# A state-space stage in another order, the second bias of an 8-expert mixture at its end, and unread matrix products in TensorE's waits

**Trace summary.** How to read it: one execution, slowest core, us unless ns; L and a number is a source line. 1 busy time by engine, 2 the same in 40 slices (tenths; PEclk the granted TensorE clock), 3 DMA queues, 4 the chain that set the end, 5 groups by cost and what they waited for, 6 DMA issues and landing times.

```text
span 2188.2 us, 34357 instructions
## 1 busy us (share of the span) xinstructions
PE 1954.2 (89%) x11619; PEld 1541.0 (70%) x11629; DVE 1097.8 (50%) x2037; ACT 777.7 (36%) x2860; POOL 459.8 (21%) x502
## 2 busy tenths in 40 slices
PE   7999987987989976997999989999879976788998
PEld 6999975645665654555899879889769963555675
DVE  4444546765236756563666544444431125785444
ACT  2222225664126753222555522222213322562222
POOL 0111122123001101111344301101012210211773
PEclk9999998996999988998999999999869986798999
DMA  9000000000020000103000030000035536000333
GB/s 310 1 0 0 0 13 33 1 1 0 0 99 1 1 1 29 43 14 154 1 0 0 0 154 1 0 0 1 19 123 190 176 116 202 4 1 22 95 104 123
DMA packets 38327, 111.39 MB, mean 51 GB/s; under 512 B 7214, under 2 KB 20726, under 8 KB 32118
## 3 DMA queue, kind: packets, MB, share of 16 engines
q1 hardware_dynamic: 31494, 91.54, 12.1%
q0 software_dynamic: 6720, 18.36, 2.6%
HBM read 97.56 MB, written 12.32 MB: 50 GB/s over the span
## 4 chain that ended last, share of the span: by engine, by line
PE 78%; DVE 10%; issue 5%; ACT 4%; DMA 1%; POOL 1%; DVEq 0%; SPq 0%; ACTq 0%; POOLq 0%
PE bank L420 13%; PE bank L474 8%; PE bank L429 5%; PE bank L1419 5%; PE bank L465 4%; PE bank L1572 4%; PE bank L442 4%; PE bank L1583 4%; PE bank L689 3%; PE bank L1919 3%; PE bank L1323 3%; PE bank L1398 3%; PE bank L748 2%; ACT work L873 2%; PE bank L381 2%
## 5 line engine op out<-in xcount | busy, mean ns | idle before, releaser
L374 POOL TENSOR_TENSOR work<-work,small 128x512 f32<-128x512 f32 x98 | 102.0, 1041 | 638.7 <-DVE small L368 638.7
L420 PE MATMUL bank<-work,arena_a 128*128 128x256 f32 x1024 | 233.3, 381 | 2.4 <-issue 1.8
L420 PEld LDWEIGHTS bank<-work,arena_a 128*128 128x128 f32 x1024 | 195.4, 191 | 29.9 <-issue 2.1
L873 ACT ACTIVATE work<-bank,small 128x128 f32<-128x128 f32 x512 | 180.1, 382 | 69.7 <-DVE small L700 69.6
L602 ACT ACTIVATE work<-bank 128x512 f32<-128x512 f32 x96 | 57.3, 597 | 396.2 <-PE bank L465 396.2
L362 ACT ACTIVATE work<-bank,small 128x128 f32<-128x128 f32 x392 | 138.8, 366 | 161.8 <-DVE small L355 161.8
L689 PE MATMUL bank<-ident,work 128*128 128x128 f32 x768 | 109.6, 289 | 25.8 <-ACT work L873 11.5
L700 DVE TENSOR_REDUCE small<-bank 128x8 f32<-128x1024 f32 (+1 forms) x96 | 117.2, 1222 | 25.2 <-PE bank L748 22.6
L474 PE MATMUL bank<-arena_a,work 128*128 128x256 f32 x512 | 125.6, 389 | 1.4 <-ACT work L602 1.4
L689 PEld LDWEIGHTS bank<-ident,work 128*128 128x128 f32 x768 | 89.6, 148 | 50.7 <-ACT work L987 23.8
L429 PE MATMUL bank<-arena_a,work 128*128 128x256 f32 x512 | 121.1, 379 | 0.0
(11 more groups left out here) (352 smaller groups left out, 3856.4 us busy)
## 6 DMA issues: line engine op xcount, KB each, us to landing
arena_a<-in_fc SPq DMA_DIRECT2D x23, 1028.0 KB, 5.0
arena_b<-in_fc SPq DMA_DIRECT2D x8, 1024.0 KB, 12.6
arena_a<-pairs SPq DMA_DIRECT2D x24, 256.0 KB, 5.3
arena_a<-in_w13e SPq DMA_DIRECT2D x4, 1408.0 KB
arena_a<-in_codes SPq DMA_DIRECT2D x8, 384.0 KB, 3.1
arena_a<-in_scales SPq DMA_DIRECT2D x8, 384.0 KB, 3.7
arena_b<-in_w2e SPq DMA_DIRECT2D x2, 1408.0 KB
arena_a<-in_wq SPq DMA_DIRECT2D x4, 512.0 KB, 10.6
```

Of the source, the lines that this page charges most:

```text
L374: pool.tensor_tensor(probs, probs, rsum[:, r, 0:nh].unsqueeze(2).to_broadcast([P, nh, w]), ALU.mult).then_inc(probs_ready.sem, 1)
L420: last = pe.matmul(PJ[n][:, j * nt:(j + 1) * nt], w[:, k, h * P:(h + 1) * P], v[:, k, :], start=(k == 0), stop=(k == DC - 1))
L873: last = act.activation(PRP[u % 2][:, j * P:(j + 1) * P], SCP[u % 2][:, j * P:(j + 1) * P], ACT.Exp, bias=nmaxp[u % 2][:, j:j + 1], scale=1.0,
```

**Timings so far.**

| what | value |
| --- | --- |
| time, median of 3 runs | 2189.98 us (2186.18 to 2193.6) |
| profiled execution, its own time | 2190.37 us |
| its span in the trace | 2188.2 us |
| mean granted TensorE clock | 0.936 |
| TensorE busy (matmul) | 1954.2 us, 89% of the span |
| VectorE busy | 1097.8 us, 50% |
| ScalarE busy | 777.7 us, 36% |
| GpSimd busy | 459.8 us, 21% |
| chain that ended last, by engine | PE 78%, DVE 10%, issue 5%, ACT 4% |

**Task.**

```python
def _L2_ffn_ref(x, gate_w, gate_b, fc1_w, fc1_b, fc2_w, fc2_b, alpha):   # stage 8: E = 8, K = 2, F = 1024
    logits = xf @ gate_w + gate_b
    top_val, top_idx = jax.lax.top_k(logits, K)
    gate_score = jax.nn.softmax(top_val, axis=-1)
    onehot = jax.nn.one_hot(top_idx, E, dtype=xf.dtype)
    comb = jnp.einsum('tk,tke->et', gate_score, onehot) * alpha[:, None]
    def body(acc, p):
        w1, b1, w2, b2, w = p
        h = jax.nn.gelu(xf @ w1 + b1, approximate=False)
        y = h @ w2 + b2
        return (acc + y * w[:, None], None)
...
def _L3_attn_ref(x, Wxproj, Winproj, Woutproj, conv_w, conv_b, A_log, D):   # stage 9: S = 64 states
    x_conv = _causal_depthwise_conv(x, conv_w, conv_b)          # 4 taps
    ssm_params = jnp.einsum('bld,pd->blp', x, Wxproj)
    Bmat = ssm_params[..., :S]
    Cmat = ssm_params[..., S:2 * S]
    delta = jax.nn.softplus(ssm_params[..., 2 * S:])
    A = -jnp.exp(A_log)
    deltaA = jnp.exp(A[None, None, :] * delta)
    x_state = jnp.einsum('bld,sd->bls', x_conv, Winproj)
    Bu = delta * Bmat * x_state
    _, h = lax.associative_scan(combine, (deltaA, Bu), axis=1)   # h_t = deltaA_t * h_(t-1) + Bu_t
    h_mod = Cmat * h
    return jnp.einsum('bls,ds->bld', h_mod, Woutproj) + D[None, None, :] * x_conv
```

**Change tried.** Stage 8: the turn of the coefficients moves behind the first tile's upper product and its copy behind the second tile's turn; the bias products and their addition to `x` move behind the last tile, into other banks. `pe_keep_clock` issues products of the context (`ctxT`, float32, 512 columns) into a bank, and nobody reads them: three when TensorE enters stage 8, two behind the router's product, five behind the prefix sums, three behind the lists of slots. Stage 9: delta's projection comes first, VectorE does one tap, the start of softplus, the other two taps and the skip scaling while ScalarE does exponential and logarithm; the skip path is transposed into banks of its own ahead of the scan's result and added to `x` by pairs of sequences; the state's output products follow by pairs, each half when its half of the product with C is ready; the statistics for stage 10 are taken pair by pair here. Helpers' counts of semaphores follow.

```diff
@@ -267,7 +268,7 @@
             for t in range(n):
                 dve.bn_stats(bn[:, b + t, :], x[:, b + t, :]).then_inc(dve_own, V.up())
 
-        takes_stats = (0, 1, 3, 6, 7, 8, 10)
+        takes_stats = (0, 1, 3, 6, 7, 8, 9, 10)
 
         def norm_bank(s, q):
             return psum[q if s in (1, 3) else 3 + q]
@@ -314,6 +315,10 @@
                         act.activation(xnT[:, :, bass.ds(b * P, P)],
                                        norm_bank(s, q)[:, 0:DM].rearrange("p (c t) -> p c t", c=DC),
                                        ACT.Copy).then_inc(xnt_done.sem, 1)
+
+        def pe_keep_clock(bank, n):
+            for _ in range(n):
+                pe.matmul(bank[:, :], ctxT[:, 0, 0:P], ctxT[:, 1, 0:512], start=True, stop=True, skip_group_check=True)
 
         def pe_norm(s, step=1):
...
@@ -1507,7 +1512,7 @@
         xdT = [work[:, 5696 + 256 * r:5696 + 256 * (r + 1)] for r in range(2)]
         hT = [work[:, 6208 + 1024 * r:6208 + 1024 * (r + 1)] for r in range(2)]
         yb = [work[:, 8256 + 256 * r:8256 + 256 * (r + 1)] for r in range(3)]
-        bias_banks, turn_banks, upper_banks, lower_banks = psum[3:7], (psum[0], psum[7]), psum[1:5], psum[5:7]
+        bias_banks, turn_banks, upper_banks, lower_banks = psum[1:5], (psum[0], psum[7]), psum[1:5], psum[5:7]
 
         def pe_norm_rows(s):
             for b in range(B):
@@ -1533,13 +1538,18 @@
 
         def pe_dispatch():
             pe_route(8, gatew8)
+            pe_keep_clock(psum[1], 2)
             pe.wait_ge(picked_ready, 1)
             pe_prefix(r8, psum[6], upper16, ones16).then_inc(prefix_ready, 1)
+            pe_keep_clock(psum[1], 5)
             pe.wait_ge(placed_ready, 1)
             pe_slot_lists(r8, psum[7]).then_inc(slots_ready, 1)
+            pe_keep_clock(psum[1], 3)
+
+        def pe_turn_coefs():
             pe.wait_ge(coefs_ready, 1)
             for b in range(B):
-                last = pe.transpose(psum[1 + b // 4][0:8, (b % 4) * P:(b % 4 + 1) * P], dense8[:, b, :], ident[:, :])
+                last = pe.transpose(psum[5 + b // 4][0:8, (b % 4) * P:(b % 4 + 1) * P], dense8[:, b, :], ident[:, :])
             last.then_inc(coefs_turned, 1)
 
         def pe_bias():
@@ -1562,8 +1572,6 @@
                 w = rows_(up_ring[i % 3], 0, 2, 1024)
                 pe.wait_ge(turned_copied, i + 1)
                 pe.wait_ge(up_loaded[i % 3], 16 * (i // 3 + 1))
-                if i == 1:
-                    pe.wait_ge(bias_added, 1)
                 for f in range(8):
                     if i >= 2 and f % 4 == 0:
                         pe.wait_ge(gelu_ready, 8 * (i - 2) + f + 4)
@@ -1578,6 +1586,8 @@
             def lower(i, e):
                 if i >= 2:
                     pe.wait_ge(lower_copied, i - 1)
+                else:
+                    pe.wait_ge(coefs_copied, 1)
                 for f in range(8):
                     pe.wait_ge(gelu_ready, 8 * i + f + 1)
                     last = pe.matmul(lower_banks[i % 2][:, 0:DM], hT[i % 2][:, f * P:(f + 1) * P],
@@ -1591,11 +1601,13 @@
                     turn(i + 1)
                 upper(i)
                 if i == 0:
+                    pe_turn_coefs()
                     pe.wait_ge(loaded["fc2"], 16 * 8)
                 else:
                     lower(i - 1, e)
                 e = pe.value_load(r8.expert_of[0:1, i:i + 1], min_val=0, max_val=7)
             lower(NT8 - 1, e)
+            pe_bias()
...
@@ -1729,10 +1741,11 @@
                               ).then_inc(dve_own, V.up())
             own()
             dve.tensor_tensor(dense8, r8.chosen_place[:, 0, :, :], r8.chosen_place[:, 1, :, :], ALU.add).then_inc(coefs_ready, 1)
+        def dve_copy_coefs():
             dve.wait_ge(coefs_turned, 1)
             for h in range(2):
-                dve.tensor_copy(coefT8[:, h * 512:(h + 1) * 512], psum[1 + h][0:8, :]).then_inc(dve_own, V.up())
-            own()
+                dve.tensor_copy(coefT8[:, h * 512:(h + 1) * 512], psum[5 + h][0:8, :]).then_inc(dve_own, V.up())
+            dve.wait_ge(dve_own, V.now())
             dve.sem_inc(coefs_copied, 1)
 
         def dve_experts():
@@ -1749,19 +1762,20 @@
                 dve.tensor_copy(yb[i % 3], lower_banks[i % 2][:, 0:DM]).then_inc(lower_copied, 1)
 
             turned(0)
+            for i in range(NT8):
+                if i + 1 < NT8:
+                    turned(i + 1)
+                if i:
+                    lowered(i - 1)
+                else:
+                    dve_copy_coefs()
+            lowered(NT8 - 1)
             dve.wait_ge(bias_ready, 1)
             for q in range(4):
                 pair_ = x[:, 2 * q:2 * q + 2, :]
                 dve.tensor_tensor(pair_, pair_, bias_banks[q][:, :].rearrange("p (t n) -> p t n", t=2), ALU.add
                                   ).then_inc(dve_own, V.up())
             dve.wait_ge(dve_own, V.now())
-            dve.sem_inc(bias_added, 1)
-            for i in range(NT8):
-                if i + 1 < NT8:
-                    turned(i + 1)
-                if i:
-                    lowered(i - 1)
-            lowered(NT8 - 1)
             for q in range(4):
                 dve.wait_ge(back_loaded[q], 32)
...
@@ -2223,6 +2237,7 @@
         wC = rows_(arena_a, 14528, 2, 64)
         wD = rows_(arena_a, 14656, 2, 64)
         wIn = rows_(arena_a, 14784, 2, 64)
+        skip_banks, scan_banks = (psum[4], psum[5], psum[0], psum[1]), (psum[6], psum[7], psum[2], psum[3])
         wOut = arena_a[0:64, 14912:15168]
         cw = small[:, 544:552].rearrange("p (c k) -> p c k", c=DC)
         cbias = small[:, 552:554]
@@ -2231,55 +2246,75 @@
         nega = small[0:64, 557:558]
 
         def dve_scan():
+            def own():
+                dve.wait_ge(dve_own, V.now())
+
             dve.wait_ge(loaded["w9"], 16 * 9)
             dve.wait_ge(xnt_done.sem, xnt_done.at(B))
             xk = [xnT[:, k, :].rearrange("p (b t) -> p b t", b=B) for k in range(DC)]
+
+            def tap(d):
+                for k in range(DC):
+                    dve.scalar_tensor_tensor(xc[k][:, :, d:P], xk[k][:, :, 0:P - d], cw[:, k, 3 - d:4 - d],
+                                             xc[k][:, :, d:P], ALU.mult, ALU.add).then_inc(dve_own, V.up())
+
             for k in range(DC):
                 dve.tensor_scalar(xc[k], xk[k], cw[:, k, 3:4], cbias[:, k:k + 1], ALU.mult,
                                   ALU.add).then_inc(dve_own, V.up())
-            for d in range(1, 4):
-                dve.wait_ge(dve_own, V.now())
-                for k in range(DC):
-                    dve.scalar_tensor_tensor(xc[k][:, :, d:P], xk[k][:, :, 0:P - d], cw[:, k, 3 - d:4 - d],
-                                             xc[k][:, :, d:P], ALU.mult, ALU.add).then_inc(dve_own, V.up())
-            dve.wait_ge(dve_own, V.now())
-            dve.sem_inc(aux3_ready.sem, 1)
-            for k in range(DC):
-                dve.tensor_scalar(dx[:, k, :], xc[k].rearrange("p b t -> p (b t)"), dskip[:, k:k + 1], None,
-                                  ALU.mult).then_inc(dve_own, V.up())
-
-            dve.wait_ge(aux_ready.sem, aux_ready.at(3))
+            own()
+            tap(1)
+            dve.wait_ge(aux_ready.sem, aux_ready.at(1))
             for i in range(2):
                 half = slice(i * 512, (i + 1) * 512)
                 dve.tensor_scalar(sp_[:, half], psum[4 + i][0:64, :], 0.0, None, ALU.max).then_inc(dve_own, V.up())
                 dve.tensor_scalar(sn_[:, half], psum[4 + i][0:64, :], 0.0, None, ALU.min).then_inc(dve_own, V.up())
-            dve.wait_ge(dve_own, V.now())
+            own()
             dve.tensor_tensor(sn_, sn_, sp_, ALU.subtract).then_inc(aux4_ready.sem, 1)
+            for d in (2, 3):
+                tap(d)
+                own()
+            dve.sem_inc(aux3_ready.sem, 1)
+            for k in range(DC):
+                last = dve.tensor_scalar(dx[:, k, :], xc[k].rearrange("p b t -> p (b t)"), dskip[:, k:k + 1], None, ALU.mult)
+            last.then_inc(skip_scaled, 1)
             dve.wait_ge(aux5_ready.sem, aux5_ready.at(1))
-            dve.tensor_tensor(dl_, dl_, sp_, ALU.add).then_inc(dve_own, V.up())
-            dve.wait_ge(dve_own, V.now())
-            dve.sem_inc(aux6_ready.sem, 1)
+            dve.tensor_tensor(dl_, dl_, sp_, ALU.add).then_inc(aux6_ready.sem, 1)
+            dve.wait_ge(aux6_ready.sem, aux6_ready.at(1))
+            dve.wait_ge(aux_ready.sem, aux_ready.at(2))
             for i in range(2):
                 half = slice(i * 512, (i + 1) * 512)
-                dve.tensor_tensor(bu_[:, half], dl_[:, half], psum[i][0:64, :], ALU.mult).then_inc(dve_own, V.up())
-            dve.wait_ge(dve_own, V.now())
+                last = dve.tensor_tensor(bu_[:, half], dl_[:, half], psum[i][0:64, :], ALU.mult)
+            last.then_inc(gates_used, 1)
+            dve.wait_ge(gates_used, 1)
             dve.wait_ge(aux2_ready.sem, aux2_ready.at(1))
             for i in range(2):
```

(69 more changed lines are left out.)

**Effect.** The edit saved 1.2% of the run time.

The changed kernel took 2164.74 us (median of four runs, 2162.01 to 2165.14), the kernel before 2189.32 us beside it: a ratio of 0.9882, with a 95% interval of 0.9866 to 0.9899. That is 24.6 us less.

A forecast was written before the change was run, and what follows sets the result against it. TensorE was taken to set the pace only in the experts, dispatch alternating VectorE and TensorE, the state-space stage a VectorE chain ending on TensorE. Gains 4 + 4 + 17 = 25 us gave 2165 us, range 2157 to 2174.

The forecast's parts named there:

- The sum of 25 us: Whole kernel: 4 us from moving coefficients and bias, 4 from the unread products, 17 from the state-space stage.
- What follows the scan: Stage 9 behind the product with C: ends near 1844.5 instead of 1861.47 us, 17 us less including the front.
- The front of stage 9: Stage 9 up to the last product by C: delta path overlaps the taps, so it comes some 3 us earlier.
- The move of coefficients and bias: Stage 8 ahead of the first expert: tile 0 turns 5.7 us earlier, minus 1.5 us for coefficient transposes: 4 us gained.
- The predicted turn: Stage 8, tile 0: its turn can start near 1613.5 us, after the first gather issued at 1607.76 lands.
- The coefficient transposes: Stage 8: eight transposes, now behind expert 0, cost 1.5 us of the move's gain.
- the bias products are free at the end: End of stage 8: the bias products cost nothing where VectorE idles 6.27 us for the rows coming back.
- The unread products: Stage 8: 13 products mostly hide in waits; holding the clock at 1.00 saves some 6 us, counted as 4.
- hold the clock at 1.00 for the dispatch: Stage 8: if held, the 7.00 us route and the first upper products lose some 6 us; 4 counted.
- the first upper product, counted as a gain of theirs: Stage 8, first expert: 6.20 us against 3.74 if the unread products hold the clock at 1.00.
- The fear that the first three push the transposes by 0.3 to 2.7 us: Entry of stage 8: the first three unread products may delay the transposes by 0.3 to 2.7 us.
- The other side: Unread products fully exposed at the low level (22 us), holding no clock: 2191 us; within 0.3% 0.03, slower 0.01.

**Why the prediction was right, and which of its steps were off.**

**The main cause.** The kernel went from 2189.32 to 2164.74 us, 24.6 us less (ratio 0.9882, interval 0.9866 to 0.9899), where 25 us less were predicted. The largest part is the end of the state-space stage (stage 9), from the product with C to the next norm: 23.47 us before, 9.53 us after, since the skip path, the single output products and the statistics no longer stand there one behind the other. Two thirds of the gain are this stage: 54.4 us before, 38.3 us after, and 38.1 us when the new stage 9 was put alone into the kernel before, which then took 2173.87 us (ratio 0.9918). The mixture (stage 8) gives 8.1 us, about 5 by the move of coefficients and bias and 3 by the unread products. The two stages don't depend on each other in any way that these runs show. The sum of 25 us (4 for the move, 4 for the unread products, 17 for the state-space stage) was met so closely partly by luck: the move gave about 1 us more than predicted, the other two about 1 us less each, and 1.3 us of the difference between the two traces lie ahead of the mixture, in code that is the same.

**What follows the scan (predicted: the stage ends near 1844.5 us instead of 1861.5, 17 us less with the front).** Right: the stage gave 16.2 us, 13.9 of them behind the product with C, from which the predicted end was 9.5 us away and the measured one 9.53 (23.47 before). There TensorE of the kernel before had eight rounds of 2.30 us, each at a clock of 0.50 and each with four instructions for the skip path's products with the identity. With the skip path transposed in TensorE's idle time, sixteen instructions of 1.97 us in all at 1.00, that part takes 9.53 us. Undone one at a time, the transposes put back behind the scan cost 5.3 us, and the statistics put back into stage 10 cost 2.1 us. The third part is read from a trace and was not undone by itself: with the transposes back behind the scan, a pair of sequences takes 3.04 us where two rounds of before took 4.60, which is 6.2 us over four pairs (two transpose instructions a sequence for four of the identity products). The three come to 13.6 us beside the 13.9. What then sets the pace is VectorE: in the kernels that keep all three, TensorE's output products took from 5.22 us (the clock at 1.00 for the first 2.1 us) to 7.19 us (at 0.50 throughout), and the part behind C 9.52 to 9.66 us; in the changed kernel a pair took VectorE 1.37 to 1.38 us (1.5 in the prediction), without a wait for TensorE.

**The front of stage 9 (predicted: the product with C some 3 us earlier).** The direction was right, the term too large: 2.2 us in the two traces. The last projections no longer hold up softplus, but VectorE now does the other taps and the skip's scaling while ScalarE works, so the addition that completes softplus comes 10.0 us after VectorE's first instruction on delta's projection instead of 7.3. One thing was not predicted: the clock rose from 0.50 to 1.00 8.5 us after TensorE's first transpose in the stage, where before it had risen after some 3.7, and delta's projection took 5.7 us. With the old order of projections and taps and such a late clock, VectorE stood 3.89 us for the last projection and the front was 4.5 us longer. The new order needs just the first third of the projections before it goes on, and a late clock hardly shows in it: 28.7 to 28.9 us to C with the late one, 28.4 and 28.6 us with an early one.

**The move of coefficients and bias (predicted: 4 us).** It is worth 4.8 to 5.2 us: stage 8 takes 222.3 us without any unread product and 227.1 to 227.5 us with the bias in its old place. Tile 0 was turned 11.46 us after the first gather was issued, now 6.45 us after it, and it waits for that gather: 5.0 us gained there. The predicted turn, 5.7 us after the gather's issue, was 0.7 us too early. The coefficient transposes cost 1.04 us behind expert 0, where 1.5 was counted. That leaves 4.0 us; the rest is the first tile's upper product, 6.18 and 6.20 us with the bias in its old place and 5.11 us without unread products and the bias moved, a gain that the prediction had put down to the unread products. That the bias products are free at the end was right: 3.72 us there, and VectorE still waits 0.53 us for the rows coming back.

**The unread products (predicted: 4 us gained of some 6, if they hold the clock at 1.00).** They gave 3.2 us up to the first gather and 2.9 in the whole of stage 8, and the step was right for three of thirteen. The three at the entry of stage 8 keep the clock at 1.00, where without any unread product it was at 0.50 from 1.4 us into the stage: through the norm's transposes, which take 2.84 instead of 3.65 us, a gain the prediction did not count, and into the route, whose 32 instructions take 4.66 instead of 7.00 us. With these three alone stage 8 takes 219.2 us, with all thirteen 219.4, with none 222.3. That they might hold the clock at 1.00 for the dispatch was wrong: it falls at about 1587 us in the middle of the route, and the two products behind the route run at 0.50. An instruction of the unread products took 0.43 us at 1.00 and 0.85 us at 0.50 (from the start of one of their weight loads to the next, L321), double as predicted, and all 26 took 15.5 us. Later the ten did raise it, to 1.00 from 1594 to 1600 us and from 1604 to 1610, where the kernel without unread products stayed at 0.50; but it was down to 0.50 again when the first upper product began, and TensorE's own instructions in between, the prefix sums at 1592.7 us and the lists of slots at 1600.3 us, both fell where the clock was at 0.50. And the first upper product, counted as a gain of theirs (6.20 us down to 3.74), went down to 4.94 us, but to 5.11 us without a single unread product. It took 4.90 to 5.11 us in five of the six kernels with the bias moved, with unread products or without (6.42 us in the sixth, which has all thirteen), and 6.18 and 6.20 us in the two with the bias ahead of it: the shortening goes with the move and not with the unread products. The fear that the first three push the transposes by 0.3 to 2.7 us didn't come true: the transposes begin 2.31 us after the stage's first norm instruction, before 2.37.

**The other side (2191 us).** It needed the unread products exposed at the low clock, where an instruction did take the 0.85 us counted (at 0.50). TensorE was through with each group before its next input came, so nothing of them was exposed.

**What stays open.** The clock rose at different places of the same code from run to run (stage 8 took 221.1 us in one kernel whose stage 8 was that of the changed kernel, with a first upper product of 6.42 us instead of 4.94). Why the clock rises sooner in the first upper product once the bias is gone (2.5 us after its start, 5.0 before) wasn't tried, nor why it rises later in stage 9 behind the new stage 8 in five of six executions, and not in the sixth.

**What to carry to other kernels.**

Look for work that is off the chain by its data but on it by its place in an engine's queue: the bias between router and experts, the skip path behind the scan, the statistics behind the last addition. Each was free, or nearly so, in a wait of the same engine nearby, but none was worth exactly its busy time: the bias products had been busy for 7.19 us and their move with the coefficients gave about 5, since the first gather's landing then came last; the statistics had been busy for 2.71 us and gave 2.1. Unread products paid here where the clock was still at 1.00 and TensorE's own work followed at once; test each group alone, for ten of thirteen gave nothing that shows. Where TensorE stands at a low clock in a tail, as at 0.50 here, count its instructions first: the skip path of a sequence was two transposes, and four instructions as products with the identity.

**What the runs showed of the hardware that was not expected.**

In three of the eight traces TensorE's clock rose when, since a wait of over 15 us, TensorE had run nothing but transposes. In the kernel with the statistics in stage 10, TensorE had been idle for over 15 us, began the norm's sixteen transposes of stage 9 at 1805.87 us and its first projection at 1810.04 us; the windows of that stretch:

```profile
1806.00:1808.00 2.00, 2.00 (x10) 1.84 (x11) 1.77 (x6) 1.15 (x3) 0.00 (x0) 0.50 1.02 428
1808.00:1809.00 1.00, 1.00 (x7) 1.00 (x6) 0.53 (x2) 0.85 (x3) 0.00 (x0) 0.51 0.96 406
1809.00:1810.00 1.00, 0.34 (x3) 0.10 (x1) 0.00 (x0) 0.95 (x3) 0.00 (x0) 1.00 1.08 462
```

The granted clock went from 0.50 to 1.00 3.1 us after the first of them, before any other product was issued; the kernel before and the one with the new stage 9 alone show the same rise ahead of their projections, 3.6 and 4.0 us after the first. It can't be counted on: in the five other traces, with the same sixteen transposes, the clock rose only 8 to 9 us after the first of them, under the projections.

The clock also fell while TensorE was busy: in the changed kernel it went from 1.00 to 0.50 between 1586 and 1588 us, with TensorE busy for all 2.00 us of that window in the router's products of 8 columns. And the same code took a different time at a different clock: from stage 10's norm to the end the profiled executions took 326.4 to 327.1 us in seven kernels, where the clock was at 1.00 24 us into the stage, and 332.1 us in the one with the skip path late, where it was at 0.50 until 35 us into it.
